# The b2 bias of a mixture-of-experts layer added at the eviction instead of in the accumulation, and row transposes placed one step earlier

**Profile.** The page is one execution under the profiler, slowest core; times in us unless marked ns, Lnnn a source line. Parts: engine busy times, 40 slices in busy tenths (PEclk is TensorE's granted clock), DMA queues, the critical chain, the costliest instruction groups (busy, mean ns, idle before and its releaser), DMA issues.

```text
span 1170.6 us, 12716 instructions; the slowest of 8 cores (1159.9 to 1170.6 us)
## 1 busy us (share of the span) xinstructions
PE 1024.9 (88%) x4875; PEld 456.5 (39%) x4875; DVE 201.3 (17%) x581; ACT 278.9 (24%) x419; POOL 182.9 (16%) x229
## 2 busy tenths in 40 slices
PE   2766302999999999999999999999999999999994
PEld 0322101444444444444444444444444444444441
DVE  1365673001100110000100010002001200110542
ACT  0243201430133013301330133012310231023732
POOL 0012403020032003110320032003200311021001
PEclk9666555999999999999999999999999999999997
DMA  9696995999999999999999999999999999999981
GB/s 271 179 300 135 202 197 99 170 169 187 169 169 158 183 168 169 158 186 170 170 161 185 170 164 158 184 171 157 161 184 171 150 161 183 170 172 161 328 315 72
DMA packets 39099, 210.42 MB, mean 180 GB/s; under 512 B 4416, under 2 KB 4800, under 8 KB 22144
## 3 DMA queue, kind: packets, MB, share of 16 engines
q0 software_dynamic: 28544, 165.70, 83.9%
q1 hardware_dynamic: 9552, 42.73, 10.9%
q10 hardware_dynamic: 944, 1.17, 0.4%
HBM read 306.08 MB, written 37.75 MB: 294 GB/s over the span
## 4 chain that ended last, share of the span: by engine, by line
PE 85%; DVE 6%; DMA 3%; issue 3%; ACT 1%; POOL 0%; ACTq 0%; DVEq 0%; POOLq 0%
PE bank L586 39%; PE bank L607 38%; DMA b1f<-b 2%; PE bank L612 2%; DVE sq_scr L765 2%; PE bank L563 1%; PE bank L439 1%; ACT exT L984 1%; PE bank L456 1%; PE bank L447 1%; DMA exg<-x1bf,idx 1%; DVE ring L742 1%; DVE ring L738 1%; PE bank L518 0%; PE bank L520 0%
## 5 line engine op out<-in xcount | busy, mean ns | idle before, releaser
L586 PE MATMUL bank<-exT,ring 128*128 128x512 bf16 x2048 | 456.1, 386 | 13.0 <-ACT exT L984 12.5
L607 PE MATMUL bank<-ring,big 128*128 128x512 bf16 x2048 | 456.4, 379 | 0.0
L586 PEld LDWEIGHTS bank<-exT,ring 128*128 128x128 bf16 x2048 | 202.1, 99 | 261.3 <-issue 29.9
L607 PEld LDWEIGHTS bank<-ring,big 128*128 128x128 bf16 x2048 | 195.0, 98 | 236.1 <-issue 12.7
L995 ACT ACTIVATE big<-bank,b1f 128x512 bf16<-128x512 f32 x256 | 175.8, 687 | 287.4 <-PE bank L586 287.4
L347 POOL DMA_DIRECT2D ring<-w x128 | 73.9, 589 | 469.4 <-PE bank L586 204.3
L984 ACT ACTIVATE exT<-bank 128x1024 bf16<-128x1024 bf16 x32 | 32.5, 1023 | 457.8 <-PE bank L563 457.8
L852 DVE TENSOR_SCALAR outsb<-bank,G 128x512 f32<-128x512 f32 x56 | 42.0, 751 | 485.4 <-PE bank L612 485.4
L355 POOL DMA_INDIRECT exg<-x1bf,idx x32 | 33.2, 1036 | 149.6 <-DVE idx L835 142.0
L834 DVE COPY dg<-bank 128x20 f32<-128x20 f32 x8 | 1.4, 179 | 299.4 <-DMA x1acc<-outsb,idx 266.5
L371 POOL DMA_INDIRECT x1acc<-outsb,idx x28 | 44.5, 1588 | 8.5 <-issue 6.4
(11 more groups left out here) (162 smaller groups left out, 341.8 us busy)
## 6 DMA issues: line engine op xcount, KB each, us to landing
ring<-w POOLq DMA_DIRECT2D x128, 1024.0 KB, 32.3
big<-xT SPq DMA_DIRECT2D x4, 2048.0 KB, 13.5
ring<-x1acc SPq DMA_DIRECT2D x16, 512.0 KB, 14.5
out<-ring SPq DMA_DIRECT2D x16, 512.0 KB, 10.2
ring<-x SPq DMA_DIRECT2D x3, 2048.0 KB, 19.2
x1acc<-ring SPq DMA_DIRECT2D x3, 2048.0 KB, 11.9
x1bf<-ring POOLq DMA_DIRECT2D x3, 1024.0 KB, 14.2
outsb<-x SPq DMA_DIRECT2D x1, 2048.0 KB, 29.3
```

The costliest lines, as they stand in the source:

```text
L586: mm = tensor.matmul(bank[kk % 2][:], slot[gi % RING][:, kt, 128 * jj:128 * (jj + 1)], exT2[e % 2][:, kt * KSEL:(kt + 1) * KSEL], start=(k ...
L607: mm = tensor.matmul(PS4[sN][:], h1T(8 * q + f)[:, 128 * sN:128 * (sN + 1)], slot[gi % RING][:, f, :], start=(q == 0 and f == 0), stop=False)
```

**Old kernel.**

| | before |
|---|---|
| median of 3 runs | 1169.81 us (1168.06 to 1171.84) |
| the profiled execution: time, span of its slowest core | 1172.16 us, 1170.6 us |
| TensorE matmul busy | 1024.9 us, 88% of the span |
| VectorE, ScalarE, GpSimd busy | 201.3, 278.9, 182.9 us |
| chain that ended last, by engine | PE 85%, DVE 6%, DMA 3%, issue 3% |
| the chain, by line | L586 39%, L607 38%, L612 2%, L563 1% |
| L612 (b2 matmuls) | 64, mean 385 ns |
| weight loads (ring<-w) | 128 of 1024 KB, median 32.3 us to landing |

**Task.**

```python
x = _layernorm(x + _L0_attn_ref(x, L0_attn_Wq, L0_attn_Wk, L0_attn_Wv, L0_attn_Wo), axis=-1)
# _L0_ffn_ref, E, K, F = 8, 512, 4096:
logits = jnp.einsum('bsh,eh->bse', x, Wg)
Sm = jnp.swapaxes(jax.nn.softmax(logits, axis=-1), 1, 2)
G, I = jax.lax.top_k(Sm, K)
ex = jnp.take_along_axis(x[:, None, :, :], I[..., None], axis=2)
h1 = jax.nn.gelu(jnp.einsum('bekh,ehf->bekf', ex, W1) + b1[None, :, None, :])
out = jnp.einsum('bekf,efh->bekh', h1, W2) + b2[None, :, None, :]
out = G[..., None] * out
new_x = jnp.zeros_like(x).at[jnp.arange(b)[:, None, None], I].add(out)
...
x = _layernorm(x + ffn, axis=-1)
```

**Modification.** The b2 row is loaded for one expert at a time. Two matmuls an expert (t_b2), in stage 1, put b2 on all partitions in PSUM bank 7; VectorE copies it to SBUF (b2_copy), fills the output buffer with gate times b2 (b2_fill), and the eviction becomes a multiply-add onto that buffer. For the last expert gate times b2 is added to the gathered rows instead. The eight b2 matmuls per expert in stage 2 are gone. The row transposes for the next expert follow the last piece of the first half and the first three pieces of the second half. The load of b2 on the GpSimd queue waits for the two b2 matmuls of the expert before, where it waited for the last output tile of two experts before.

```diff
@@ -177,7 +177,8 @@
         idx2 = [sb(f"idx{i}", [128, NS], I32) for i in range(2)]
 
         b1f = sb("b1f", [128, E, FT])
-        b2bf2 = [sb(f"b2bf{i}", [1, D], BF16) for i in range(2)]
+        b2bf = sb("b2bf", [1, D], BF16)
+        b2bc = sb("b2bc", [128, D], BF16)
         cb = sb("cb_s", [128, 1060], BF16)
         cf = sb("cf_s", [128, 138])
         step_s = sb("step_s", [128, ROUNDS, 8], I32)
@@ -273,7 +274,10 @@
         s_ext = sem("s_ext")
         s_exe = sem("s_exe")
         s_wld = [sem(f"s_wld{i}") for i in range(RING)]
-        s_b2p = [sem("s_b2a"), sem("s_b2b")]
+        s_b2p = sem("s_b2p")
+        s_b2m = sem("s_b2m")
+        s_b2c = sem("s_b2c")
+        s_b2v = sem("s_b2v")
         s_tffn = sem("s_tffn")
         s_vffn = sem("s_vffn")
         s_affn = sem("s_affn")
@@ -358,10 +362,9 @@
                     ).then_inc(s_gat, 16)
 
             def b2load(e):
-                if e >= 2:
-                    gpsimd.wait_ge(s_tffn, out_done(e - 2, 1, NS - 1))
-                gpsimd.dma_start(out=b2bf2[e % 2][:],
-                                 in_=b2_d[e:e + 1, :]).then_inc(s_b2p[e % 2], 16)
+                if e > 0:
+                    gpsimd.wait_ge(s_b2m, 2 * e)
+                gpsimd.dma_start(out=b2bf[:], in_=b2_d[e:e + 1, :]).then_inc(s_b2p, 16)
 
             def scatter_adds(e):
                 if e > 0:
@@ -377,7 +380,6 @@
             gpsimd.wait_ge(s_woT, 16)
             gpsimd.tensor_copy(woT_b, woT_f).then_inc(s_woTb, 1)
             b2load(0)
-            b2load(1)
             for g in range(NG):
                 gpsimd.wait_ge(s_nmr, g + 1)
                 for c in range(4 * g, 4 * g + 4):
@@ -407,8 +409,8 @@
                     scatter_adds(e - 1)
                 if k == 3 and e + 1 < E:
                     gathers(e + 1)
-                if k == 12 and e + 2 < E:
-                    b2load(e + 2)
+                if k == 12 and e + 1 < E:
+                    b2load(e + 1)
             gpsimd.wait_ge(s_ext, NS * E)
             gpsimd.wait_ge(s_gsc, 16 * NS * (E - 1))
             for sN in range(NS):
@@ -564,6 +566,13 @@
                                           exg[:, sN, 128 * kt:128 * (kt + 1)], identb)
                 mm.then_inc(s_ext, 1)
 
+            def t_b2(e, hh):
+                tensor.wait_ge(s_b2p, 16 * (e + 1))
+                if 2 * e + hh > 0:
+                    tensor.wait_ge(s_b2c, 2 * e + hh)
+                tensor.matmul(bank[7][:], ones_b[:], b2bf[0:1, 512 * hh:512 * (hh + 1)],
+                              start=True, stop=True).then_inc(s_b2m, 1)
+
             t_dispatch(0)
             for sN in range(NS):
                 t_exT(0, sN)
@@ -574,6 +583,8 @@
                 for g8 in range(8):
                     if g8 == 2 and e + 1 < E:
                         t_dispatch(e + 1)
+                    if g8 == 3 or g8 == 5:
+                        t_b2(e, (g8 - 3) // 2)
                     gi = e * NPC + g8
                     tensor.wait_ge(s_wld[gi % RING], 16 * (gi // RING + 1))
                     for jj in range(4):
@@ -588,7 +599,6 @@
                                                exT2[e % 2][:, kt * KSEL:(kt + 1) * KSEL],
                                                start=(kt == 0), stop=(kt == HT - 1))
                         mm.then_inc(s_tffn, 1)
-                tensor.wait_ge(s_b2p[e % 2], 16 * (e // 2 + 1))
                 if e > 0:
                     tensor.wait_ge(s_vffn, VB)
                 for hh in range(2):
@@ -607,16 +617,16 @@
                                 mm = tensor.matmul(PS4[sN][:],
                                                    h1T(8 * q + f)[:, 128 * sN:128 * (sN + 1)],
                                                    slot[gi % RING][:, f, :],
-                                                   start=(q == 0 and f == 0), stop=False)
+                                                   start=(q == 0 and f == 0),
+                                                   stop=(q == 3 and f == 7))
                             if q == 3:
-                                mm = tensor.matmul(PS4[sN][:], ones_b[:],
-                                                   b2bf2[e % 2][0:1, 512 * hh:512 * (hh + 1)],
-                                                   start=False, stop=True)
                                 mm.then_inc(s_tffn, 1)
                         if q < 3:
                             mm.then_inc(s_tffn, 1)
-                        if hh == 1 and e + 1 < E:
-                            t_exT(e + 1, q)
+                        if e + 1 < E and hh == 0 and q == 3:
+                            t_exT(e + 1, 0)
+                        if e + 1 < E and hh == 1 and q < 3:
+                            t_exT(e + 1, q + 1)
 
         @block.vector
         def _(vector):
@@ -838,20 +848,38 @@
                 vg(vector.tensor_tensor(gsum[:], dg[:, :, 2], dg[:, :, 3], ALU.add))
                 vg(vector.tensor_tensor(G2[e % 2][:], gsum[:], dg[:, :, 4], ALU.add))
 
+            def b2_copy(e):
+                for hh in range(2):
+                    hs = slice(512 * hh, 512 * (hh + 1))
+                    vector.wait_ge(s_b2m, 2 * e + hh + 1)
+                    vector.tensor_copy(b2bc[:, hs], bank[7][:]).then_inc(s_b2c, 1)
+
+            def b2_fill(e):
+                vector.wait_ge(s_b2c, 2 * e + 2)
+                for sN in range(NS):
+                    vector.tensor_scalar(outsb[:, sN, :], b2bc[:], G2[e % 2][:, sN:sN + 1],
+                                         None, ALU.mult).then_inc(s_b2v, 1)
+
             picks(0)
             slots_of(0)
             for e in range(E - 1):
                 picks(e + 1)
+                b2_copy(e)
                 slots_of(e + 1)
+                if e > 0:
+                    vector.wait_ge(s_gsc, 16 * NS * e)
+                else:
+                    vector.wait_ge(s_x1st, 16 * NG)
+                b2_fill(e)
+                vector.wait_ge(s_b2v, NS * (e + 1))
                 for hh in range(2):
                     for i in range(NS):
                         sN = S_ORDER[hh][i]
-                        if hh == 0 and i == 0 and e > 0:
-                            vector.wait_ge(s_gsc, 16 * NS * e)
+                        hs = slice(512 * hh, 512 * (hh + 1))
                         vector.wait_ge(s_tffn, out_done(e, hh, i))
-                        vector.tensor_scalar(outsb[:, sN, 512 * hh:512 * (hh + 1)],
-                                             PS4[sN][:], G2[e % 2][:, sN:sN + 1],
-                                             None, ALU.mult).then_inc(s_vffn, 1)
+                        vector.scalar_tensor_tensor(outsb[:, sN, hs], PS4[sN][:],
+                                                    G2[e % 2][:, sN:sN + 1], outsb[:, sN, hs],
+                                                    ALU.mult, ALU.add).then_inc(s_vffn, 1)
 
             def stats2(c):
                 vector.wait_ge(s_x2ld[c], 16)
@@ -878,11 +906,18 @@
                 vg(vector.bn_stats(fin_st[:, sN, 6 * hh:6 * hh + 6], outsb[:, sN, hs]))
 
             EARLY_CH = 12
+            b2_copy(E - 1)
             stats2(0)
             for c in range(EARLY_CH):
                 stats2(c + 1)
                 shift_of(c)
             vector.wait_ge(s_xsel, 16 * NS)
+            vector.wait_ge(s_b2c, 2 * E)
+            for sN in range(NS):
+                xs = xsel[sN // 2][:, sN % 2, :]
+                vector.scalar_tensor_tensor(xs, b2bc[:], G2[(E - 1) % 2][:, sN:sN + 1], xs,
+                                            ALU.mult, ALU.add).then_inc(s_b2v, 1)
+            vector.wait_ge(s_b2v, NS * E)
             for i in range(NS):
                 last_half(0, i)
             for c in range(EARLY_CH, NCH):
```

**Estimate beforehand.** TensorE, busy almost throughout, was taken to set the end: 1170 - 31 (20 for b2 matmuls, 11 for transposes) = 1139 us; with about 13 us lost to late transfers and VectorE additions, 1152 us, range 1138 to 1164.

**Outcome.** Change in run time: -0.9%.

The changed kernel takes 1159.72 us (median of 4 runs), the kernel before 1169.44 us: a ratio of 0.991, 95% interval 0.9894 to 0.9926. One of the four runs was in the chip's slower state (1258.52 us) and is left out of the ratio. The profiled execution took 1159.26 us, its slowest core, core 6, 1157.7 us. In the kernel before the slowest core was core 4 with 1170.6 us.

The account below looks back on a forecast made before the run.

Parts of the forecast that it names:

- The b2 matmuls: Stage 2 on TensorE: two b2 matmuls per expert instead of eight, 0.42 us each, 20 us gone over eight experts.
- The transposes: Expert boundaries: row transposes one step earlier hide TensorE's 1.59 us wait for ScalarE's copy, 7 x 1.59 = 11 us.
- What comes back: Last expert: late scatter of expert 6 and four VectorE additions before the first eviction delay the last half, about 13 us.
- VectorE's new copies, fills and adds lie in long idle stretches, except at the end: VectorE's added work for b2 was taken to fit into idle time everywhere but the end; no cost counted before that.
- The transfers' own work: DMA work estimated at 113 to 119 us per expert against TensorE's new 115.4, falling behind up to a few us each.
- The strongest way to no gain: DMA cannot go faster, earlier gathers hold TensorE every expert, VectorE delays the last half: about 1171 us; within 0.3%: chance 0.04.
- The four additions at the end: Last expert, VectorE: four new 1024-wide additions, about 1.4 us each, stand before the first eviction the last half's matmuls need.

**Why the prediction came out as it did.**

The prediction was 1152 us, with a range of 1138 to 1164; measured are 1159.7 us. Its mechanism was right: TensorE's gain is real, the transfers fall behind, and the last expert gives a part back. Its sizes were not: it put the gain at 31 us and the loss at 13 us, and the traces show about 42 us (33 us on a core that had no drop of the clock, see below) and 28 us. Both were too small, so the two errors partly cancel; that the time lies within the range is owed to that in part.

**The main cause, shown.** TensorE's period per expert fell from 119.52 us (117.83 on some cores) to 113.54 us where it does not wait, worth some 40 us on a slow core, and the slowest core's span fell by 12.9 us, from 1170.6 to 1157.7 us. The rest went into waits of TensorE, which on the core that is now slowest (core 6) are 16.2 us before the matmuls of the last expert's second half of output columns ("the last half"), 10.7 us for b2 rows and 1.3 us for gathered rows. Behind them are the transfers. The scatter that adds the rows of the expert before the last one is issued 31 us earlier than before and has landed only 9 us earlier (slowest cores); the loads of its rows, the statistics of 13 row groups and the first eviction of the last expert follow one after the other, and the last half waits for that eviction. The DMA share was 1.02 before and is 1.02 now, so the share alone doesn't tell who ends last. A cut of the traffic does: with half a weight piece per expert not loaded, the changed kernel took 1142.2 us, 17.5 us less, while the same cut in the kernel before left it at 1169.1 us (ratio 1.0004). Before, TensorE ended last; now the transfers do. The weights, the scatter and the b2 rows are issued on one queue, and no run moved the scatter ahead of the weights in it, so whether the bytes alone or also the place in the queue makes the scatter late is open.

**The b2 matmuls: right.** The forecast was 6 fewer per expert at 0.42 us, 20 us. With the b2 change alone (1166.5 us) the period was 115.29 us, 2.54 us under the 117.83 us that some cores had before, against 6 x 0.42 = 2.52, and 20.3 us over eight experts.

**The transposes: right for the wait.** The forecast was 7 x 1.59 us = 11 us for TensorE's wait for ScalarE's copy of the last transposed rows, at seven expert boundaries. With the transposes alone moved (1162.8 us) the period was 116.08 us, 1.75 us under 117.83, 12.3 us for seven.

**A drop of the clock: not in the sum.** 117.83 us is a period without something that the prediction read past, though its own rows show it: on most cores the period before was 119.52 us, because TensorE's granted clock fell to half behind that wait. In the row of the wait the first 64 matmuls of stage 1 took 15.66 us; they take 13.97 us at the full clock. Core 4 of the kernel before lost 1.69 us in this way at each of six boundaries, 10 us. With the transposes alone moved, which removes the wait, the drop is gone (116.08 us at every boundary before the last expert); with the b2 change alone, which leaves the wait, it is gone as well (115.29 us). So it belongs to neither part alone and counts once: 20 + 12 + 10, about 42 us on such a core, not 31.

**What comes back: too small.** The forecast was about 13 us, all before the last half. Core 6 waited 16.2 us there, and a wait that was not in the sum came ahead of it: the b2 row, loaded one expert ahead on the same queue as the weights, took some 45 us to arrive (issued at 636.41 us, used at 682.19 us), and such rows held TensorE four times, 10.7 us in all. The step "VectorE's new copies, fills and adds lie in long idle stretches, except at the end" looked at the engines of the new b2 path and not at its load. With that load issued seven weight pieces earlier the waits for it went away, TensorE waited for gathered rows instead (14.7 us on the slowest core), and the time did not fall (1165.5 us).

**The transfers' own work** was estimated at 113 to 119 us per expert, without a row to work it out from. In the changed kernel the period is 113.54 to 113.71 us for the first experts, while weights are ahead, and then 121.44, 114.28 and 118.16 us on core 6 (between first evictions, the first of these at 620.43 and 741.87 us), 118.0 us on average, within the estimate. A sum for core 6 alone: its span before was 1161.4 us, with no drop of the clock and 1.6 us of wait before the last half; less 20.3, 12.3 and 1.6 us, and with 16.2, 10.7 and 1.3 us of new waits, it makes 1155.4 us. The clock fell behind two of the waits for b2 (below), 1.7 us each if it costs what it did before: 1158.8 us, against 1157.7 measured.

**The strongest way to no gain** (gathers that hold TensorE in every expert, about 1171 us) did not come about: core 6 waited 1.3 us for gathers in all.

**The four additions at the end** of gate times b2 to the gathered rows were put at 5.6 us; they took 5 us in the trace (1105.31 to 1110.36). Leaving them out shortened the way from the landing of that scatter to the end of the kernel from 86.8 to 81.0 us on the slowest core; the time stayed at 1160.2 us, because the scatter landed 6 us later in that run, which is not explained.

**What to carry to other kernels.**

Where TensorE is busy nearly throughout and the DMA share is near 1 as well (88% and 1.02 here), the two can be tied. Before counting TensorE's gain as time, count the transfers of a period and ask who ends last once TensorE is faster, and at which point of the program the lag will be collected. Here it was the last expert, where a scatter, loads, statistics and an eviction hang on one another. A small load can take as long as the large ones on its queue (45 us for one row of b2 here), so it belongs in the sum even when it moves next to nothing. And a short wait of TensorE can cost more than itself (1.69 us more here, behind a wait of 1.59 us): look at the granted clock and at the time of the matmuls right behind it.

**What was not expected of the hardware.**

**The clock behind a short wait.** Windows of the kernel before, core 4, behind the wait of 1.59 us that ended at 559.57 us (columns: busy time of PE, PEld, DVE, ACT, POOL, then TensorE's clock, DMA share, GB/s):

```profile
561.00:562.00 1.00, 1.00 (x4) 0.40 (x3) 0.29 (x2) 0.00 (x0) 0.00 (x0) 0.50 0.84 148
...
564.00:565.00 1.00, 1.00 (x7) 0.46 (x5) 0.00 (x0) 0.03 (x1) 0.00 (x0) 1.00 1.09 180
```

The clock was 0.50, the lower of its two levels (1.2 of 2.4 GHz), and four matmuls ran in a microsecond instead of seven. With the b2 change alone the same wait was still there (12.8 us in eight waits on core 7), but no period without a wait for b2 was over 115.43 us on any core: the drop depends on more than the wait, and what else it takes is open. The changed kernel has it on core 6 behind its waits for b2 of 4.67 and 2.93 us, and not behind those of 0.69 and 2.39 us. These are the windows behind the one of 4.67 us, which ended at 682.19 us:

```profile
683.00:684.00 1.00, 1.00 (x4) 0.32 (x3) 0.36 (x1) 0.00 (x0) 0.00 (x0) 0.50 1.03 172
...
688.00:690.00 2.00, 1.95 (x10) 0.88 (x9) 0.00 (x0) 0.96 (x2) 0.00 (x0) 1.00 0.98 168
```

The Trainium skill, TensorE: Matmul & The Clock Gate, Part 1: The HAM clock gate, says that idleness takes the array to half its clock and activity gives it back; the rows agree, 0.50 and then 1.00. Why the same wait of 1.59 us was followed by a drop in one kernel and by none in another is not settled by it.

**A fast and a slow core in most pairs.** Spans of the profiled executions, in us:

| cores | 0, 1 | 2, 3 | 4, 5 | 6, 7 |
|---|---|---|---|---|
| before | 1166.6, 1166.8 | 1167.5, 1168.3 | 1170.6, 1166.7 | 1161.4, 1159.9 |
| changed | 1155.0, 1141.3 | 1157.1, 1141.5 | 1136.7, 1151.8 | 1157.7, 1148.0 |
| transposes alone | 1144.7, 1158.4 | 1139.5, 1156.8 | 1143.2, 1161.2 | 1158.2, 1139.7 |

In this execution of the kernel before, neighbours agreed within 4 us; where the transfers end last, one of two neighbours is 10 to 19 us ahead of the other, now the even one, now the odd one, and the time is that of the later. Single executions differ: over 27 executions of the kernel before, the gap between neighbours was 4.7 us in the median and up to 15.1 us; over four of the transposes alone it was 12.9 to 18.5 us, and over four of the changed kernel 1.9 to 16.2 us, 12 us in the median. The gap is thus a tendency and no sure sign. The Trainium skill, HBM Reference, Specifications (TRN2), says that two cores share a memory domain and its bandwidth; the pairs in the table would fit that, and no run here tests it.

**A matmul of one row.** A b2 matmul with one row of ones added 0.42 us to a row of 128-row matmuls that take 0.216 us each, for the same 512 columns; the period with the b2 change alone agrees (2.54 us for six fewer).
